# Loads for the later stages issued behind head group 3's stack loads instead of head group 1's, in an eight-core transformer layer

## The chip, the cores and the metric

One Trainium2 chip (trn2), all 8 cores. Each core takes one of the 8 batch elements and runs the same program, with no exchange between cores. The metric is device microseconds of the slowest core for one execution.

## The reference

One layer, for x of shape (8, 512, 256) in float32:

```
Q, K, V = x Wq^T, x Wk^T, x Wv^T                  16 heads; 16 + 16 columns of Q and K (two branches), 32 of V
A1, A2  = causal softmax of Q1 K1^T / 4 and of Q2 K2^T / 4
O       = (A1 - lam A2) V                         lam per head, from lq1, lk1, lq2, lk2
O       = O / rms(O) * rms_scale * 0.2            rms over the 32 columns of a head
x1      = layernorm(x + O Wo^T)
xn, sn  = rmsnorm(x1), rmsnorm(slot_embeds)       8 experts, 128 slots each
logits  = xn sn^T;  dispatch = softmax over tokens;  combine = softmax over all 1024 slots
eo_e    = gelu(dispatch_e^T xn W1_e + b1_e) W2_e + b2_e
out     = layernorm(x1 + combine eo)
```

## The kernel before

Everything of a core's batch element stays in SBUF. The program has two parts: attention (about the first 160 us of the profiled execution) and the mixture of experts behind it.

**Attention.** The 16 heads are worked in order, 4 to a head group (group 0 is heads 0 to 3, up to group 3). The five engines and SyncE (SP) each walk one list, `ORDER`, built by `attention_order` (L78 to L144), and each picks the steps that are its own, so each engine works strictly in that order. For each group and for b = 0 (queries) and 1 (keys):

- the steps Q0, Q1, Q2, QK are the projection on TensorE (L506);
- QH is ScalarE's copy of the high part out of PSUM into a staging buffer (L756). There are two staging buffers; the n-th projection (n = 2 x group + b) uses buffer n mod 2. From n = 2 on, ScalarE first waits at L753 until the stores of projection n - 2 have left that buffer (`stage_out`);
- QL is VectorE's low part into the same buffer (L950, L953). Then SP stores both halves to a scratch tensor in HBM, `qk_scr` (L458; two issues of 256 KB for one projection).

Behind the stores for b = 1, SP calls `load_stack` twice (L434 to L449): it waits for the stores of that projection, and for groups 2 and 3 also until the scores of the last head of the group two before have been made (L439), since the two pairs of stack buffers take turns. Then it loads the query stack (4 issues, 768 KB) and the key stack (4 issues, 768 KB) from `qk_scr`. A group's first score step waits for all of its stack loads (L528).

The projections of groups 0 and 1 are made before the first head. Those of groups 2 and 3 lie between the steps of heads 1 to 5; below they are called by their QH: (2,0), (2,1), (3,0), (3,1). (3,0) is the first of them whose buffer was used by another of them, (2,0). In `ORDER`, ScalarE comes to QH of (3,0) right behind its first exponential of head 4:

```
E4,0 T2,0 QH3,0 S4,4 E4,1 T2,1 CR3,0 QL3,0 Q03,1 S5,0 E4,2 ...
```

For each head, S are the score matmuls (L533) with the causal mask added (L543), E the row maximum on VectorE (L990, L994) and the exponential on ScalarE (L773), CR, CW, CD the weighting of branch 2 (VectorE L1004, L1009, L1015; GpSimd L873), T the transposes (L558), TE their copies out of PSUM (ScalarE L781, VectorE L1000), PV the product with V (L579). The normalisation of a group's output is MS (TensorE, L591), MR, RW, RT, RX. MS of group 0 comes in head 10; before it TensorE waits until five loads have landed (L589), and in the same step MR GpSimd waits for the same five (L898) before it scales the output weights (L899) and takes a power for the normalisation (L903):

```
L588  if a == 0:
L589      pe.wait_ge(late_in, 16 * 5)
```

**The moved loads** (L463 to L471) are nine issues on SP's queue, made once, behind the stack loads of group 1: `w_o` (output weights, 512 KB), `rms_col`, `head_mean`, `x_res` (x, 512 KB) and `gamma`, which all count on `late_in`; the biases `b1_sb` and `b2_sb` (32 KB and 1024 KB, counted on `b_in`); and the two weight matrices of expert 0 (1024 KB each, counted on `w_in[0]`). Together they are 4.2 MB. Who needs them: the five of `late_in` MS and MR of group 0 as above; `x_res` also the residual steps WR (L606) at the end of attention, `gamma` the layernorm (L1065); the biases and the expert's weights the mixture of experts (L679, L819, L836, L1126).

The weights of experts 1 to 7 (L475 to L482) are issued by SP only once the scores of all heads are done (L474).

**Mixture of experts.** Logits, dispatch, the eight experts and the combination follow another list, `MIX`, which the change does not touch.

Of the kernel before, what the change touches and what calls it, by code (L numbers as in the profile page):

```python
# [69 lines left out]
W_SLOTS, W_EARLY, W_STACKS = 5, 1, 3  # L70
# [94 lines left out]
def layer(nc, t, out):  # L165
    ctx = ExitStack()
    with ctx:
        def sem(name):
            return ctx.enter_context(nc.semaphore(name))

        def place(name, shape, at, dt=F32):
            size = (2 if dt is BF16 else 4) * int(np.prod(shape[1:]))
            end = at + (size + 31) // 32 * 32
            assert end <= nc.sbuf_usable_end, (name, end)
            return nc.alloc_sbuf_tensor_at(name, shape, dt, offset=at), end
# [3 lines left out]
        def keep(name, shape, dt=F32):  # L179
            tensor, top[0] = place(name, shape, top[0], dt)  # L180
            return tensor
# [3 lines left out]
        gamma = keep("gamma", [P, D])  # L185
        x_res = keep("x_res", [P, NT, D])
        sn_at = top[0]
        sn_t = keep("sn_t", [P, DC, E * S])
        w_o = keep("w_o", [P, HG, D])
        rms_col = keep("rms_col", [P, 1])  # L190
        head_mean = keep("head_mean", [P, GH])
        on = keep("on", [P, HG, N])
        b1_sb = keep("b1_sb", [P, E, HC])
        b2_sb = keep("b2_sb", [P, E, D])
# [17 lines left out]
        w1_sb, w2_sb, w2_lo = [], [], []  # L212
# [33 lines left out]
        a = base  # L246
        for k in range(AT_SLOTS - 3, AT_SLOTS):
            tensor, a = place(f"attn_t{k}", [P, PAIRS], a)
# [3 lines left out]
        slot_raw, a = place("slot_raw", [P, E, D], top[0] - 4 * PAIRS * (2 * (P_SLOTS - 1) + AT_SLOTS - 3))  # L252
        slot_n, a = place("slot_n", [P, E, D], a)
        slot_gamma, a = place("slot_gamma", [P, D], a)
        lam_in, a = place("lam_in", [P, 2, 2, H, DH], a)
        lam_dot, a = place("lam_dot", [P, 2, H], a)
# [79 lines left out]
        def s_seq(h, u):  # L336
            return NU * h + u
# [3 lines left out]
        w_in = [sem(f"w_in{e}") for e in range(E)]  # L341
# [84 lines left out]
        with nc.Block() as block:  # L426

            @block.sync
            def _(sp):
                sp.dma_start(w_qk[:, 0], t["w_qk"][:, 0]).then_inc(first_in, 16)  # L430
                sp.dma_start(w_qk[:, 1:], t["w_qk"][:, 1:]).then_inc(qk_in, 16)
                sp.dma_start(mask[:], t["mask"]).then_inc(mask_in, 16)

                def load_stack(hg, b):  # L434
                    n = 2 * hg + b
                    sp.wait_ge(stage_out[n % 2], 32 * (n // 2 + 1))
                    if hg >= 2:

                        sp.wait_ge(scores_ready, s_seq(GH * (hg - 1) - 1, NU - 1) + 1)  # L439
                    else:  # L440

                        sp.wait_ge(stacks_zero[b], hg + 1)
                    view = qk_scr[hg, b].rearrange("h m r n -> m r h n")
                    for m in range(2):
                        for k, parts in STACK_PARTS[b]:
                            rows = slice(64 * m + DH * k, 64 * m + DH * (k + parts.stop - parts.start))
                            stack = (q_stack[hg % 2][rows, m], k_stack[hg % 2][rows])[b]
                            sp.dma_start(stack.bitcast(F32), view[m, DH * parts.start:DH * parts.stop])\
                                .then_inc(stack_in[hg % 2], 16)  # L449

                for kind, a, b in ORDER:
                    if kind != "QL":
                        continue

                    n = 2 * a + b
                    for part, made in enumerate((qk_hi, staged)):
                        sp.wait_ge(made, n + 1)
                        sp.dma_start(qk_scr[a, b].rearrange("h m (l r) n -> l (h m) r n", l=2)[part],  # L458
                                     stage[n % 2][:, part, :].bitcast(F32)).then_inc(stage_out[n % 2], 16)
                    if b == 1:  # L460
                        for k in range(2):
                            load_stack(a, k)
                    if (a, b) == (1, 1):  # L463

                        for dst, name, s in ((w_o, "w_o", late_in), (rms_col, "rms_col", late_in),
                                             (head_mean, "head_mean", late_in), (x_res, "x", late_in),
                                             (gamma, "gamma", late_in), (b1_sb, "b1", b_in), (b2_sb, "b2", b_in)):
                            sp.dma_start(dst[:], t[name]).then_inc(s, 16)
                        for e in range(W_EARLY):
                            sp.dma_start(w1_sb[e][:], t["w1"][e]).then_inc(w_in[e], 16)  # L470
                            sp.dma_start(w2_sb[e][:], t["w2"][e]).then_inc(w_in[e], 16)  # L471


                sp.wait_ge(scores_ready, NU * H)  # L474
                for e in range(W_EARLY, E):  # L475
                    if e == W_EARLY + W_STACKS:

                        sp.wait_ge(sl_ready, 2 * DC)
                    if e >= W_SLOTS:
                        sp.wait_ge(eo_ready, e - W_SLOTS + 1)  # L480
                    sp.dma_start(w1_sb[e % W_SLOTS][:], t["w1"][e]).then_inc(w_in[e], 16)
                    sp.dma_start(w2_sb[e % W_SLOTS][:], t["w2"][e]).then_inc(w_in[e], 16)  # L482
                for qt in range(NT):
                    sp.wait_ge(ln_done, qt + 1)
                    sp.dma_start(out[P * qt:P * qt + P, :], x_res[:, qt, :]).then_inc(out_stored, 16)
                sp.wait_ge(out_stored, 16 * NT)
# [724 lines left out]
```

## Time and profile before

| | |
|---|---|
| time, median of 3 runs | 269.29 us (269.16 to 269.30) |
| the profiled execution's own time | 269.57 us |
| its slowest core's span (core 5) | 267.8 us |
| spans of the 8 cores | 264.1 to 267.8 us |
| busy on core 5: TensorE / VectorE / ScalarE / GpSimd | 226.6 / 196.8 / 158.1 / 73.8 us |
| moved by DMA on core 5 | 34.27 MB, of which 31.17 MB on SP's queue |

The trace has every instruction of every core with its start, its length, the time that its engine stood idle before it, and what ended that idle time. Times in rows are microseconds from the start of that core's span, except where ns is written. A row `xN` merges N instructions. DMA rows of SP and ScalarE (SPq, ACTq) show the issue; the landing is given apart. The clock is the share of full speed that was granted to TensorE in a stretch (1.00 is 2.4 GHz, 0.50 is 1.2 GHz). A row for a stretch A:B has, in this order, its length, the busy time of TensorE's matmuls and of its weight loads, of VectorE, ScalarE and GpSimd (each with its count of instructions), the granted clock, the mean busy share of the 16 DMA engines, and GB/s.

### The profile page before, as it was taken

To read this page: it belongs to the slowest core of one execution; us is meant where nothing else is said; L and a number is where in the kernel's file an instruction comes from. 1 tells how busy PE (TensorE), PEld (TensorE's weight loads), DVE (VectorE), ACT (ScalarE), POOL (GpSimd) and SP (SyncE) were. 2 spreads that over 40 slices of the span, in tenths; PEclk is the share of its full clock that TensorE was granted. 3 is DMA by queue.
4 is the path that set the end of the run, shared out by engine and by line. 5 is a ranking of instruction groups with operands and counts; after the bars stand their busy time and mean duration, and the time that the engine had idled before them with its cause. 6 is when DMAs were issued, how large, how long until landed. Compare 5 with 4: busy or idle time off the path is not lost.

```text
span 267.8 us, 4390 instructions; the slowest of 8 cores (264.1 to 267.8 us)
## 1 busy us (share of the span) xinstructions
PE 226.6 (85%) x1560; PEld 182.6 (68%) x1560; DVE 196.8 (73%) x410; ACT 158.1 (59%) x446; POOL 73.8 (28%) x97
## 2 busy tenths in 40 slices
PE   0896488995989887987999877998999799999990
PEld 0752256773766666665678665777999799899990
DVE  2164468882687888899784457785799999999955
ACT  1103367782798878787875214784856399795100
POOL 5018001110122323842265128000000029094003
PEclk9998956998699999999999997999999999999996
DMA  6979779996950930000049950000049798000002
GB/s 171 306 225 187 126 202 156 315 346 196 169 173 7 175 61 2 1 1 2 0 143 310 306 188 1 0 0 2 0 130 302 214 308 296 11 0 0 2 1 78
DMA packets 10966, 34.27 MB, mean 128 GB/s; under 512 B 1600, under 2 KB 2624, under 8 KB 8640
## 3 DMA queue, kind: packets, MB, share of 16 engines
q1 hardware_dynamic: 10080, 31.17, 43.7%
q10 hardware_dynamic: 864, 2.82, 3.2%
q8 instruction: 12, 0.20, 0.3%
q14 instruction: 10, 0.08, 0.1%
HBM read 29.26 MB, written 4.72 MB: 127 GB/s over the span
## 4 chain that ended last, share of the span: by engine, by line
PE 39%; DVE 30%; DMA 15%; ACT 10%; issue 3%; POOL 2%; SPq 0%; POOLq 0%; DVEq 0%; ACTq 0%
DMA qk_scr<-stage 9%; PE psum L558 8%; ACT prob L773 6%; DVE w_lo L1120 5%; PE psum L533 4%; PE psum L506 4%; DMA k_stack<-qk_scr 3%; PE psum L579 3%; DVE h_hi L1112 3%; DVE max_run L1124 3%; DVE h_lo L1113 2%; DMA x_t<-in_x_t 2%; DVE neg_max L994 2%; DVE logits L1143 2%; PE psum L614 2%
## 5 line engine op out<-in xcount | busy, mean ns | idle before, releaser
L773 ACT ACTIVATE prob<-psum,neg_max 128x512 f32<-128x512 f32 (+3 forms) x128 | 66.6, 538 | 19.3 <-DVE neg_max L994 12.9
L533 PE MATMUL psum<-k_stack,q_stack 128*128 128x512 f32 (+3 forms) x128 | 42.3, 405 | 14.8 <-ACT prob L773 12.6
L994 DVE TENSOR_REDUCE neg_max<-psum 128x1 f32<-128x384 f32 (+1 forms) x96 | 44.1, 500 | 6.3 <-PE psum L543 5.5
L558 PE MATMUL psum<-ident,prob 128*128 128x128 f32 x320 | 43.2, 276 | 0.0
L533 PEld LDWEIGHTS psum<-k_stack,q_stack 128*128 128x128 f32 x128 | 23.0, 208 | 27.9 <-ACT prob L773 22.8
L873 POOL TENSOR_TENSOR prob<-prob,weight 128x128 f32<-128x128 f32 (+1 forms) x32 | 15.9, 517 | 79.5 <-DVE weight L1009 79.5
L558 PEld LDWEIGHTS psum<-ident,prob 128*128 128x128 f32 x320 | 36.2, 143 | 0.8 <-issue 0.4
L689 PE MATMUL psum<-slots_t,w 128*128 128x128 f32 x256 | 30.0, 275 | 0.9 <-ACT slots_t L817 0.9
L689 PEld LDWEIGHTS psum<-slots_t,w 128*128 128x128 f32 x256 | 29.3, 192 | 1.2 <-issue 1.1
L773 ACT ACTIVATION_READ_ACCUMULATOR prob<-psum,neg_max 128x1 f32 x128 | 27.5, 215 | 0.0
L506 PE MATMUL psum<-x_t,w_qk 128*128 128x256 f32 x64 | 21.0, 456 | 7.4 <-DMA x_t<-in_x_t 7.4
L543 PE MATMUL psum<-mask_b,ident_b 128*128 128x256 bf16 (+1 forms) x80 | 22.5, 281 | 0.0
L845 ACT ACTIVATE w_hi<-w 128x1024 fp32r<-128x1024 f32 x16 | 16.1, 1058 | 9.6 <-PE psum L702 7.4
L1120 DVE TENSOR_TENSOR w_lo<-w,w_hi 128x1024 fp32r<-128x1024 f32 x16 | 21.4, 1380 | 0.2 <-ACT w_hi L845 0.2
L827 ACT ACTIVATE h_sb<-psum,b_sb 128x128 f32<-128x128 f32 x64 | 17.9, 374 | 5.5 <-PE psum L689 5.5
L700 PE MATMUL psum<-w_hi,h_hi 128*128 128x256 f32 x64 | 18.8, 293 | 0.7 <-DVE h_lo L1113 0.6
L506 PEld LDWEIGHTS psum<-x_t,w_qk 128*128 128x128 f32 x64 | 13.4, 235 | 8.6 <-DMA x_t<-in_x_t 7.4
L781 ACT ACTIVATE attn_t<-psum 128x512 f32<-128x512 f32 (+1 forms) x33 | 16.5, 502 | 3.3 <-PE psum L558 3.3
L701 PE MATMUL psum<-w_lo,h_hi 128*128 128x256 f32 x64 | 18.1, 283 | 0.0
L702 PE MATMUL psum<-w_hi,h_lo 128*128 128x256 f32 x64 | 18.1, 282 | 0.0
L756 ACT ACTIVATE stage<-psum 128x512 fp32r<-128x512 f32 x8 | 4.8, 604 | 22.1 <-DMA qk_scr<-stage 13.2
L1000 DVE COPY attn_t<-psum 128x512 f32<-128x512 f32 x15 | 10.3, 686 | 9.4 <-PE psum L558 9.4
(139 smaller groups left out, 461.1 us busy)
## 6 DMA issues: line engine op xcount, KB each, us to landing
w<-in_w SPq DMA_DIRECT2D x16, 1024.0 KB, 9.2
qk_scr<-stage SPq DMA_DIRECT2D x16, 256.0 KB
q_stack<-qk_scr SPq DMA_DIRECT2D x8, 256.0 KB, 5.6
k_stack<-qk_scr SPq DMA_DIRECT2D x8, 256.0 KB, 7.0
slot_raw<-in_slot ACTq DMA_DIRECT2D x1, 1024.0 KB, 12.1
q_stack<-qk_scr SPq DMA_DIRECT2D x8, 128.0 KB, 4.6
k_stack<-qk_scr SPq DMA_DIRECT2D x8, 128.0 KB, 7.5
b_sb<-in_b SPq DMA_DIRECT2D x1, 1024.0 KB, 12.3
```

Source lines behind the costliest of these rows:

```text
L506: last = mm(misc_bank(n)[:, cols], w_qk[:, a, b, c, :], x_t[:, c, cols], start=c == 0, stop=c == DC - 1)
L533: mm(s_bank(n)[:, col:col + KEYS[qt]], q_stack[hg % 2][:, branch, a % GH, P * qt:P * qt + P], k_stack[hg % 2][:, a % GH, 0:KEYS[qt]], star ...
L543: mm(out, ident_b[:], mask_b[:, 0:blocks, :], start=False, stop=True, skip_group_check=True)\
L558: last = mm(t_bank(n)[:, col + P * (qt - j):col + P * (qt - j) + P], prob[a % P_SLOTS][:, branch, P_COL[qt] + P * j:P_COL[qt] + P * j + P] ...
L689: last = mm(h_bank(n)[:, S * q:S * q + S], w1_sb[k][:, c, P * hc:P * hc + P], slots_t[:, c, S * e:S * e + S], start=c == 0, stop=c == DC - 1)
L700: mm(eo_bank(e), hi, w2_hi[e % 2][:, hc, :], start=hc == 0, stop=False)
L701: mm(eo_bank(e), hi, w2_lo[k][:, hc, :], start=False, stop=False)
L702: last = mm(eo_bank(e), lo, w2_hi[e % 2][:, hc, :], start=False, stop=hc == HC - 1)
L773: last = ac(prob[a % P_SLOTS][:, branch, P_COL[qt]:P_COL[qt] + KEYS[qt]], s_bank(n)[:, col:col + KEYS[qt]], ACT.Exp, scale=-1.0, bias=neg_ ...
L827: last = ac(h_sb[e % 2][:, hc, :], h_bank(n)[:, S * q:S * q + S], ACT.Gelu, bias=b1_sb[:, e, hc:hc + 1])
L994: last = v.tensor_reduce(neg_max[:, a, branch, qt:qt + 1], s_bank(n)[:, col:col + KEYS[qt]], AX.X, ALU.min)
L1120: v.tensor_tensor(w2_lo[e % W_SLOTS][:, 4 * k:4 * k + 4, :], w2, w2_hi[e % 2][:, 4 * k:4 * k + 4, :].bitcast(F32), ALU.subtract).then_inc( ...
```

## The change

SP issues the nine loads once the whole of `ORDER` is through, that is behind the stack loads of group 3, and before it waits for the scores of all heads. Nothing else differs: the same loads, sizes, destinations and semaphores.

```diff
@@ block.sync, in the loop over ORDER
                     if b == 1:
                         for k in range(2):
                             load_stack(a, k)
-                    if (a, b) == (1, 1):
-                        for dst, name, s in ((w_o, "w_o", late_in), (rms_col, "rms_col", late_in),
-                                             (head_mean, "head_mean", late_in), (x_res, "x", late_in),
-                                             (gamma, "gamma", late_in), (b1_sb, "b1", b_in), (b2_sb, "b2", b_in)):
-                            sp.dma_start(dst[:], t[name]).then_inc(s, 16)
-                        for e in range(W_EARLY):
-                            sp.dma_start(w1_sb[e][:], t["w1"][e]).then_inc(w_in[e], 16)
-                            sp.dma_start(w2_sb[e][:], t["w2"][e]).then_inc(w_in[e], 16)
+
+                for dst, name, s in ((w_o, "w_o", late_in), (rms_col, "rms_col", late_in),
+                                     (head_mean, "head_mean", late_in), (x_res, "x", late_in),
+                                     (gamma, "gamma", late_in), (b1_sb, "b1", b_in), (b2_sb, "b2", b_in)):
+                    sp.dma_start(dst[:], t[name]).then_inc(s, 16)
+                for e in range(W_EARLY):
+                    sp.dma_start(w1_sb[e][:], t["w1"][e]).then_inc(w_in[e], 16)
+                    sp.dma_start(w2_sb[e][:], t["w2"][e]).then_inc(w_in[e], 16)
                 sp.wait_ge(scores_ready, NU * H)
```

## Rows read from the trace of the kernel before

**Rows 1.** Spans and mean granted clock of the cores.
```profile
core 0: 264.2 us, clock 0.955
core 1: 267.7 us, clock 0.948
core 2: 267.4 us, clock 0.961
...
core 4: 267.6 us, clock 0.953
core 5: 267.8 us, clock 0.947
```

**Rows 2.** Core 5, ScalarE in order of time: QH of (2,0), (3,0) and (3,1).
```profile
47.23 0.60 ACT L756 ACTIVATE stage<-psum 128x512 fp32r<-128x512 f32 x1 [1.23 <-PE psum L506]
...
64.24 0.60 ACT L756 ACTIVATE stage<-psum 128x512 fp32r<-128x512 f32 x1 [4.04 <-DMA qk_scr<-stage]
...
71.82 0.60 ACT L756 ACTIVATE stage<-psum 128x512 fp32r<-128x512 f32 x1 [1.05 <-PE psum L506]
```

**Rows 3.** Core 5, SP's issues in order of time.
```profile
35.74 1.72 SPq L448 DMA_DIRECT2D q_stack<-qk_scr  x4
...
42.20 0.43 SPq L468 DMA_DIRECT2D gamma<-in_gamma  x1
...
44.10 2.12 SPq L471 DMA_DIRECT2D w<-in_w  x1
47.86 7.78 SPq L458 DMA_DIRECT2D qk_scr<-stage  x4
...
86.32 2.38 SPq L448 DMA_DIRECT2D q_stack<-qk_scr  x4
```

**Rows 4.** Core 5, busy time, clock, DMA share and GB/s in three stretches.
```profile
47.70:54.10 6.40, 6.36 (x44) 4.86 (x43) 5.44 (x13) 5.41 (x21) 0.97 (x2) 1.00 1.02 352
...
60.20:64.70 4.50, 2.27 (x19) 1.82 (x17) 0.00 (x0) 0.46 (x1) 0.00 (x0) 1.00 0.53 204
64.70:72.30 7.60, 6.62 (x21) 4.74 (x22) 5.44 (x13) 5.56 (x20) 1.45 (x4) 0.55 0.99 175
```

**Rows 5.** Core 0, ScalarE: QH of (2,0) and of (3,1).
```profile
49.57 0.60 ACT L756 ACTIVATE stage<-psum 128x512 fp32r<-128x512 f32 x1 [2.84 <-PE psum L506]
...
68.89 0.65 ACT L756 ACTIVATE stage<-psum 128x512 fp32r<-128x512 f32 x1
```

**Rows 6.** Core 1, ScalarE: QH of (2,0) and (3,1); then TensorE's MS of group 0.
```profile
49.76 0.60 ACT L756 ACTIVATE stage<-psum 128x512 fp32r<-128x512 f32 x1 [2.32 <-PE psum L506]
...
70.02 0.65 ACT L756 ACTIVATE stage<-psum 128x512 fp32r<-128x512 f32 x1
...
105.26 1.01 PE L591 MATMUL psum<-head_mean,o_sq 128*128 128x4 f32 x8
```

**Rows 7.** Core 2, then core 4: QH of (2,0) and (3,1); core 2's MS between.
```profile
49.88 0.60 ACT L756 ACTIVATE stage<-psum 128x512 fp32r<-128x512 f32 x1 [2.26 <-PE psum L506]
...
71.06 0.65 ACT L756 ACTIVATE stage<-psum 128x512 fp32r<-128x512 f32 x1
...
104.73 1.01 PE L591 MATMUL psum<-head_mean,o_sq 128*128 128x4 f32 x8
...
50.04 0.60 ACT L756 ACTIVATE stage<-psum 128x512 fp32r<-128x512 f32 x1 [1.50 <-PE psum L506]
...
71.73 0.60 ACT L756 ACTIVATE stage<-psum 128x512 fp32r<-128x512 f32 x1 [0.70 <-PE psum L506]
```

**Rows 8.** Core 5: GpSimd's scaling of `w_o`, then TensorE's MS of group 0.
```profile
104.70 1.12 POOL L899 TENSOR_SCALAR w_o<-w_o,rms_col 128x1024 f32<-128x1024 f32 x1
...
105.46 1.01 PE L591 MATMUL psum<-head_mean,o_sq 128*128 128x4 f32 x8
```

**Rows 9.** Core 5, DMA issues with size and us from issue to landing.
```profile
gamma<-in_gamma SPq DMA_DIRECT2D x1, 128.0 KB, 10.7
```

**Rows 10.** Core 1, busy time and clock behind the four QH (columns as in rows 4).
```profile
72.00:80.00 8.00, 6.39 (x37) 4.23 (x36) 5.73 (x17) 7.36 (x27) 1.94 (x4) 0.79 0.59 169
```

## The prediction, made before the changed kernel was run

> **What bounds the kernel now.** I began with the view of all cores, since the time is that of the slowest. Four cores stand within 0.4 us of each other, core 0 is 3.6 us ahead [rows 1]. All run one program, so the next question is where they part, and the chain of waits of core 5 says it: among the engine work it holds two long pieces of stores into `qk_scr`, one in the prologue, which the change does not touch, and one that ends in head 4. Then I read ScalarE around the second piece in order of time. QH of (3,0) starts at 64.24 after 4.04 us of idle time that a store ended [rows 2]: the staging buffer still held the stores of (2,0). These were issued from 47.86 on, behind the nine loads of 4.2 MB, the last of which was issued by 46.22 [rows 3]. So 16.4 us passed from the first store's issue until both had landed, and the DMA engines were full with 352 GB/s in the first part of that [rows 4]. I read it as the stores waiting their turn behind the bulk loads. ScalarE works in order, so with it stood VectorE (0.00 us busy in 4.5 us) and TensorE after 2.27 us of work; and when they resumed, TensorE had 0.55 of its clock in the 7.6 us that followed [rows 4], and QH of (3,1) waited 1.05 us for a projection matmul [rows 2].
>
> The reader should see two things: the stall is on the path of every engine, and it is not the same on every core.
>
> **What the change removes.** Core 0 shows the four QH without a wait for a store: from QH of (2,0) to QH of (3,1) it takes 68.89 - 49.57 = 19.32 us [rows 5]. That is the pace without the stall. What another core takes beyond it is its loss, slow clock included:
> - core 5: 71.82 - 47.23 - 19.32 = 5.27 us [rows 2];
> - core 4: 71.73 - 50.04 - 19.32 = 2.37 us, core 2: 71.06 - 49.88 - 19.32 = 1.86 us [rows 7];
> - core 1: 70.02 - 49.76 - 19.32 = 0.94 us [rows 6].
>
> The loss is large where the core came early and small where it came late: the end of the stall is set by the DMA queues, and it hides how unequal the cores are. With the loads gone, the stores of (2,0) have only group 1's stack loads ahead of them, which were issued from 35.74 on and all before the first of the nine [rows 3]. I take the whole loss away on every core, because ScalarE comes to QH of (3,0) at 64.24 - 4.04 = 60.2 us [rows 2], 12.3 us after the stores were issued at 47.86 [rows 3]. A landing up to 12.3 us after the issue leaves nothing of the wait, against 16.4 us now behind 4.2 MB.
>
> Everything behind follows at the same distance, since the rest of the program waits for engines or for loads that are themselves issued on engine progress. What is left of each core's span is then [rows 1]: core 0 264.2 (nothing to lose), core 1 267.7 - 0.9 = 266.7, core 2 267.4 - 1.9 = 265.5, core 4 267.6 - 2.4 = 265.2, core 5 267.8 - 5.3 = 262.5. The three that are not shown end earlier than core 2 as it is. So the path that sets the end passes from core 5 to core 1 or 2, and of 5.3 us that core 5 gains only 1.1 (to core 1) or 2.3 us (to core 2) count.
>
> **Core 1's slow stretch.** From QH of (3,1) to MS of group 0 core 1 takes 105.26 - 70.02 = 35.24 us [rows 6], core 5 105.46 - 71.82 = 33.64 us [rows 2, 8]. The 1.60 us go with a clock of 0.79 between 72 and 80 us on core 1 [rows 10]; ahead of it TensorE had only short gaps, and so had core 2, without a slow stretch. The rows do not show why it fell on core 1. The change shifts every core in time, so I allow that the 1.60 us vanish from core 1, and that they appear on another. If it stays on the core that comes last, the gain is 1.1 us; if not, 2.3 us. Either is as likely, and I take the middle: **1.7 us**.
>
> **What the change adds and moves.** No instruction is added. The nine issues move past, on SP's queue: the stores and stack loads of groups 2 and 3, and the waits among them. At the new place nothing stands behind them but the wait for all scores, so their issue time costs nothing, as long as heads 12 to 15 cover it; GpSimd's and ScalarE's queues issue none of them. The stores and stack loads of group 2 come earlier, and their readers (head 8) are far behind, so that gives nothing.
>
> What can be late next are the moved loads. Group 3's stack loads were issued at 86.32 [rows 3], when head 7's scores were done; GpSimd scaled `w_o` at 104.70, 18.4 us later, and MS started at 105.46, 19.1 us later [rows 8]. Both distances shift as one. The five loads land how long after the first stack load? Now, behind group 1, `gamma` was issued at 42.20 and landed 10.7 us later [rows 3, 9], at 52.9, which is 17.2 us after the first issue of group 1's stack loads at 35.74 [rows 3]. Group 3's stack loads are as large, so I expect the fifth load after 17.2 us or a little less: 1.2 us before GpSimd, 1.9 us before TensorE. **Cost 0**, hidden behind heads 8 to 10. Core 5 is where it took longest. If the cover goes by x us, TensorE stands x us at MS with the rest of head 10 and all behind it, and at worst x is on the path. The biases, expert 0's weights and x itself are first wanted at the end of attention or later, tens of microseconds on.
>
> Could 4.2 MB beside heads 8 to 10 slow the engines? While the same loads ran at 352 GB/s, TensorE was busy 6.36 of 6.40 us at clock 1.00 [rows 4], which is one head. I set 0. Nothing speaks for a gain; the 0.04 us that TensorE left free there are what the loads can have cost it, some 0.1 us over the three heads beside which they come to lie.
>
> **The sum.** In the profiled execution 269.57 us, of which 1.8 lie outside the span: 269.57 - 1.7 = 267.9 us. The median of the runs stands 0.28 us below the profiled one, so I predict **267.6 us**.
>
> A rule that speaks against the change: the Trainium skill, DMA: Bandwidth & Descriptors, section Rules for kernel authors, says to issue a DMA early, compute, and wait for its semaphore late. By it, moving loads back gains nothing, and their slack at MS falls from 105.46 - 52.9 = 52.6 us to 1.9 us [rows 3, 8, 9]. The trace shows the other side of it: the early loads stood ahead of urgent stores.
>
> **Rivals.**
> 1. **The loads come late to MS** (slower). The place is TensorE's wait ahead of MS and GpSimd's ahead of the scaling, in head 10. For it: only 1.2 to 1.9 us of slack, all cores loading at once. Against it: core 5's 17.2 us include a gap in the stack loads' issue that group 3 does not have. From 1.9 + 1.7 = 3.6 us beyond 17.2, that is a landing over 20.8 us after the first stack load, the kernel is slower; at 5 us beyond, it ends 3.1 - 1.7 = 1.4 us later: 270.7 us. Chance 0.05.
> 2. **The gain is eaten by the slow clock** (no change). Core 4 comes to (2,0) last, at 50.04 [rows 7]; with a slow stretch of 1.6 us as core 1 has, and a slower way from MS to the end (267.4 - 104.73 = 162.7 us on core 2 against 267.8 - 105.46 = 162.3 us on core 5 [rows 1, 7, 8], so 0.4 us), it ends at 265.2 + 1.6 + 0.4 = 267.2, 0.6 us below now: 268.7 us, at the edge of what can be told; any later coming to (2,0) makes it no change, 268.7 to 269.3 us. Chance 0.12.
> 3. **All of core 5's loss counts**: 269.29 - 5.27 = 264.0 us. For it: core 5 is the slowest. Against it: core 0 has no stall and ends at 264.2, so nothing under 264.2 + 1.8 - 0.28 = 265.7 us can come of this, and cores 1 and 2 lose only 0.9 and 1.9 us. Something between 265.7 and 266.4 us needs the late cores to come earlier as well. Chance 0.04.
> 4. That the change does not do what it says, the stores still waiting for something else, would leave 269.3 us; the queue has nothing else of that size ahead. Its chance is inside that of rival 2.
>
> **How the numbers follow.** My forecast has 0.79. Its two ends are 269.29 - 2.3 = 267.0 and 269.29 - 1.1 = 268.2. The range reaches down to 266.4 (late cores coming 0.6 us earlier at (2,0), where the cores shown differ by 2.8 us) and up to 269.0, to take in rival 2. Measurement can tell about 0.2% here, 0.54 us: faster is below 268.75, slower above 269.83. Faster: forecast and rival 3, 0.83; same 0.12; slower 0.05.
>
> **What would show it.** Right: no wait of QH (3,0) for a store on any core; 19.3 us from QH of (2,0) to QH of (3,1) on all cores; the stores of (2,0) landed within 12 us; core 5 no longer last, the last core one that came late to (2,0); MS and the scaling of `w_o` without a wait for a DMA. Wrong: a wait ahead of L591 or L899 that a DMA ends; QH of (3,0) or (3,1) still waiting for a store; a span of the slowest core that falls by 5 us, or by nothing with the stall gone.

## The result and the profile after

Over nine runs of each kernel in turn the changed kernel took 267.67 us (median; the kernel before beside it 269.64 us). The ratio is 0.9914, 95% interval [0.9888, 0.9939], that is 0.9% or 2.3 us (1.6 to 3.0) faster. Ratios here leave out runs in which one die was disturbed, so they aren't the quotients of medians. The profiled execution took 267.87 us, 1.70 us less than the profiled one before.

Lines behind the change stand two lower: QH is L754, the first matmul of MS L589, the scaling of `w_o` L897.

Spans of the changed kernel's cores, which answer to [rows 1]:

```profile
core 0: 262.5 us, clock 0.966
core 1: 265.4 us, clock 0.948
core 2: 263.1 us, clock 0.966
...
core 4: 262.1 us, clock 0.959
core 5: 264.8 us, clock 0.960
core 6: 266.1 us, clock 0.961
```

Cores 0, 2, 4 and 5 fell by 1.7, 4.3, 5.5 and 3.0 us; core 6 rose by 2.0 us, to the end of the list. To see why, go to its ScalarE in order of time, QH of (2,0), (2,1), (3,0) and (3,1), which answer to [rows 2, 5]:

```profile
51.48 0.60 ACT L754 ACTIVATE stage<-psum 128x512 fp32r<-128x512 f32 x1 [2.66 <-PE psum L504]
57.85 0.65 ACT L754 ACTIVATE stage<-psum 128x512 fp32r<-128x512 f32 x1
64.28 0.65 ACT L754 ACTIVATE stage<-psum 128x512 fp32r<-128x512 f32 x1
70.70 0.65 ACT L754 ACTIVATE stage<-psum 128x512 fp32r<-128x512 f32 x1
```

The wait that a store ended at QH of (3,0) is gone, here and on all eight cores. From (2,0) to (3,1) core 6 takes 70.70 - 51.48 = 19.22 us, the eight cores 19.20 to 19.26. But core 6 came to (2,0) at 51.48, 2.2 us later than its fellow of the same number before and 1.4 us later than any core then. SP's queue on core 6 shows what became of the stores and where the nine loads went [rows 3]:

```profile
52.10 7.77 SPq L458 DMA_DIRECT2D qk_scr<-stage  x4
59.98 2.59 SPq L448 DMA_DIRECT2D q_stack<-qk_scr  x4
65.17 2.94 SPq L448 DMA_DIRECT2D k_stack<-qk_scr  x4
...
85.24 2.34 SPq L448 DMA_DIRECT2D q_stack<-qk_scr  x4
...
89.52 0.43 SPq L468 DMA_DIRECT2D w_o<-in_w_o  x1
...
91.41 0.43 SPq L468 DMA_DIRECT2D gamma<-in_gamma  x1
...
93.32 0.43 SPq L471 DMA_DIRECT2D w<-in_w  x1
```

Group 2's first stack load, which waits for the stores of (2,0), goes out 7.9 us after them (59.98 against 52.10); on core 5 of before it was 16.4 us. The same row holds the stores of (2,1), as a row merges neighbours. SP came to that wait only at 59.87, behind the last of them (52.10 + 7.77), and did not stand there, so 7.9 us is the most that the stores can have taken. `gamma`, the fifth of the loads that MS wants, was issued at 91.41; from the view of its tile:

```profile
L468 SPq DMA_DIRECT2D gamma<-in_gamma x1: 434/434/434, 91.4 to 91.4; - x1
...
DMA to landing us min/median/max: 9.4/9.4/9.4
```

So it was there at 100.8, before the two that want it, GpSimd's scaling and TensorE's MS on core 6, which answer to [rows 8] and have no idle time in front:

```profile
103.62 1.13 POOL L897 TENSOR_SCALAR w_o<-w_o,rms_col 128x1024 f32<-128x1024 f32 x1
...
104.38 1.01 PE L589 MATMUL psum<-head_mean,o_sq 128*128 128x4 f32 x8
```

And the stretches of core 6 in which core 5 of before stood still and then ran at 0.55 of its clock [rows 4]:

```profile
60.20:64.70 4.50, 4.35 (x28) 3.02 (x27) 3.92 (x10) 4.50 (x17) 0.97 (x2) 1.00 0.76 203
64.70:72.30 7.60, 7.45 (x54) 5.91 (x52) 6.21 (x15) 6.33 (x22) 1.45 (x4) 1.00 0.85 155
```

VectorE is busy 3.92 of 4.50 us there and TensorE holds its full clock.

What became of the gain, in means over the eight cores of the two profiles: from (2,0) to (3,1) 21.18 us before (70.29 - 49.11) and 19.22 after (67.94 - 48.72), 1.96 us less; coming to (2,0) 0.39 us earlier, which the change does not touch.

### The profile page after: what moved, and what is told of

Read it like the earlier page. It is cut to its first block, busy times and chain, and to the rows that moved or that the text cites. A ratio compares the mean times of both kernels' runs of the same rounds, so it can differ in the third digit from the quotient of the medians.

```text
span 266.1 us, 4390 instructions; the slowest of 8 cores (262.1 to 266.1 us)
## 1 busy us (share of the span) xinstructions
PE 224.4 (84%) x1560; PEld 181.1 (68%) x1560; DVE 195.6 (74%) x410; ACT 158.0 (59%) x446; POOL 73.9 (28%) x97
## 4 chain that ended last, share of the span: by engine, by line
PE 38%; DVE 31%; ACT 14%; DMA 10%; issue 4%; POOL 2%; SPq 0%; POOLq 0%; DVEq 0%; ACTq 0%
ACT prob L771 9%; PE psum L556 7%; DVE w_lo L1118 5%; PE psum L531 4%; DMA qk_scr<-stage 4%; DMA x_t<-in_x_t 3%; PE psum L504 3%; PE psum L577 3%; DMA k_stack<-qk_scr 3%; DVE neg_max L992 3%; DVE h_hi L1110 3%; DVE max_run L1122 3%; DVE h_lo L1111 2%; DVE logits L1141 2%; PE psum L612 2%
## 5 line engine op out<-in xcount | busy, mean ns | idle before, releaser
L771 ACT ACTIVATE prob<-psum,neg_max 128x512 f32<-128x512 f32 (+3 forms) x128 | 66.8, 539 | 19.2 <-DVE neg_max L992 12.8
L531 PE MATMUL psum<-k_stack,q_stack 128*128 128x512 f32 (+3 forms) x128 | 40.1, 386 | 14.0 <-ACT prob L771 11.9
L531 PEld LDWEIGHTS psum<-k_stack,q_stack 128*128 128x128 f32 x128 | 21.5, 197 | 26.6 <-ACT prob L771 21.9
L556 PEld LDWEIGHTS psum<-ident,prob 128*128 128x128 f32 x320 | 35.6, 141 | 0.9 <-issue 0.4
L541 PE MATMUL psum<-mask_b,ident_b 128*128 128x256 bf16 (+1 forms) x80 | 21.4, 268 | 0.0
L754 ACT ACTIVATE stage<-psum 128x512 fp32r<-128x512 f32 x8 | 4.9, 616 | 20.8 <-PE psum L504 10.6
```

The source lines that it names most:

```text
L531: mm(s_bank(n)[:, col:col + KEYS[qt]], q_stack[hg % 2][:, branch, a % GH, P * qt:P * qt + P], k_stack[hg % 2][:, a % GH, 0:KEYS[qt]], star ...
L541: mm(out, ident_b[:], mask_b[:, 0:blocks, :], start=False, stop=True, skip_group_check=True)\
L556: last = mm(t_bank(n)[:, col + P * (qt - j):col + P * (qt - j) + P], prob[a % P_SLOTS][:, branch, P_COL[qt] + P * j:P_COL[qt] + P * j + P] ...
L771: last = ac(prob[a % P_SLOTS][:, branch, P_COL[qt]:P_COL[qt] + KEYS[qt]], s_bank(n)[:, col:col + KEYS[qt]], ACT.Exp, scale=-1.0, bias=neg_ ...
```

## The experiments

All kernels keep the reference's computation. Every run is compared with the kernel before on the same chip.

**1. Only the bulk moved.** Biases and expert 0's weights (3104 KB) go behind group 3; the five loads that MS wants (1154 KB) stay.

```diff
                                              (head_mean, "head_mean", late_in), (x_res, "x", late_in),
-                                             (gamma, "gamma", late_in), (b1_sb, "b1", b_in), (b2_sb, "b2", b_in)):
+                                             (gamma, "gamma", late_in)):
                             sp.dma_start(dst[:], t[name]).then_inc(s, 16)
...
+                for dst, name, s in ((b1_sb, "b1", b_in), (b2_sb, "b2", b_in)):
+                    sp.dma_start(dst[:], t[name]).then_inc(s, 16)
```

> Of the nine loads only the five that MS and the scaling of w_o need (1.2 MB) stay behind group 1; the biases and expert 0's weights (3.1 MB) go behind group 3. Theory: the stores of (2,0) have 1.2 MB ahead of them and land about 48.5 + (1.2 + 0.5) / 0.3 = 54 us, well ahead of QH of (3,0) at 60 to 63; no core waits there, 19.2 to 19.3 us from QH of (2,0) to QH of (3,1) on all cores, and the time is that of the change, ratio 0.989 to 0.994 (266.5 to 268 us). The five have landed some 50 us ahead of MS. Rival (the gain of the change comes from moving the loads to heads 8 to 10 as such, or any bulk load ahead of the stores does the harm): between the two kernels, ratio 0.995 to 1.0.

Measured: ratio 0.9889 [0.9836, 0.9942]. None of the four QH waits for a store, and from (2,0) to (3,1) all cores take 19.2 us, although 1154 KB still stand ahead of the stores of (2,0): on core 0 these were issued at 48.04 and `gamma`, the fifth load, landed at 51.8. It is not that anything stands ahead, but how much.

**2. All nine behind group 2 instead of group 3.**

```diff
-                    if (a, b) == (1, 1):
+                    if (a, b) == (2, 1):
```

> All nine loads behind the stack loads of group 2, so ahead of the stores of (3,0) and (3,1) but behind those of (2,0) and (2,1). Theory (only the stores whose staging buffer is needed again matter, and after (3,1) none is): no wait of QH of (3,0) or (3,1) for a store, and the time of the change, ratio 0.989 to 0.995. The loads land before 80 us, with some 20 us to spare at MS. Rival (stores behind bulk loads cost wherever they are, here through the stack loads of group 3, which wait for them): group 3's stack loads issued more than 10 us later than with the change, a wait ahead of head 12 and ratio 0.997 or more.

Measured: 0.9932 [0.9895, 0.9968], no wait at QH of (3,0) or (3,1). Group 3's stack loads went out at 83.4 to 88.3 us, against 81.2 to 85.2 in the changed kernel: 3.6 us later on the mean, since SP waited for stores that stood behind the bulk loads. Nobody yet waits for these stack loads.

**3. The loads where they were, but more staging buffers.** (3,0) and (3,1) get buffers of their own, in memory that is not yet in use, so ScalarE has no store to wait for.

```diff
+        stage += [place(f"stage{k + 2}", [P, 2, N], on_at + 8 * N * k, F32R)[0] for k in range(2)]
+        S_BUF = (0, 1, 0, 1, 0, 1, 2, 3)
...
-                        if n >= 2:
-                            act.wait_ge(stage_out[n % 2], 32 * (n // 2))
+                        if s_use(n) > 1:
+                            act.wait_ge(stage_out[S_BUF[n]], 32 * (s_use(n) - 1))
```

> The loads at the place of before; instead (3,0) and (3,1) get staging buffers of their own (in memory that is written only from head 11 on), so their QH needs no store to have landed. The stores of (2,0) still wait behind 4.2 MB. Theory (the path from the loads to the time goes through the reuse of the staging buffer alone): no wait of QH of (3,0), 19.2 to 19.3 us from QH of (2,0) to QH of (3,1), and the time of the change, ratio 0.989 to 0.995, although the stack loads of group 2 are still issued at 62 to 65 us. Rival (the loads harm heads 2 to 5 also in another way, or the late stack loads of group 2 do): ratio 0.996 to 1.0, with a wait of another kind in heads 4 to 8.

Measured: 0.9913 [0.9878, 0.9948], what the change gave, with the nine loads at their old place. The stores still landed late (group 2's stack loads out at 61.5 to 64.4 us), yet QH's pace was 19.2 us on all cores. So, as far as that interval tells, the whole gain is that one wait, and not the transfers' time in itself.

**4. One MB more ahead of the stores**, in the kernel before: a further weight matrix of 1024 KB, into memory that is overwritten later. (A version with 1.5 MB more gave no result.)

```diff
+                        sp.dma_start(on[:].rearrange("p a n -> p (a n)"), t["w1"][1].rearrange("p c h -> p (c h)")).then_inc(more_in, 16)
```

> The kernel before with one further load of 1.0 MB (data that nothing uses) directly behind the nine, so that 5.2 instead of 4.2 MB stand ahead of the stores of (2,0). It goes into the tensor of the normalised outputs, which is first written in head 11; VectorE waits for it there. Theory (the stores of (2,0) wait their turn behind the bulk loads, at some 300 GB/s: 4.7 MB from about 48.5 to 64.2 us on core 5): 1.0 MB more makes them land about 3.3 us later, QH of (3,0) starts at 65 to 69 us on every core and waits 3 to 8 us for a store on every core, and the time rises by 2.5 to 5 us, ratio to before 1.009 to 1.019. Rival (the stores are late for another reason, and the loads only happen to run then): QH of (3,0) at 62 to 65 us as before, ratio 0.998 to 1.002.

Measured: 1.0109 [1.0036, 1.0181]. The waits of QH (3,0) are 3.3 to 6.3 us, on the mean 4.5 (before: none shown to 4.04, mean 1.5). Of these 3.0 us, 0.5 are there because the cores came to (2,0) earlier in this profile (48.60 us on the mean, 49.11 before). The end of the stall, QH of (3,0), moved from 63.55 to 66.07 us on the mean: 2.5 us for 1.05 million bytes, that is 415 GB/s. Core 0 moved 414 GB/s from 50 to 54 us; the 352 of [rows 4] are a mean that takes in a slower start. ScalarE on core 0, (2,0) to (3,0):

```profile
46.90 0.60 ACT L758 ACTIVATE stage<-psum 128x512 fp32r<-128x512 f32 x1 [1.30 <-PE psum L508]
53.28 0.65 ACT L758 ACTIVATE stage<-psum 128x512 fp32r<-128x512 f32 x1
66.17 0.60 ACT L758 ACTIVATE stage<-psum 128x512 fp32r<-128x512 f32 x1 [6.30 <-DMA qk_scr<-stage]
```

**5. The loads held back**: in the changed kernel the nine are issued only when head 10's scores are done.

```diff
+                sp.wait_ge(scores_ready, s_seq(10, NU - 1) + 1)
                 for dst, name, s in ((w_o, "w_o", late_in), (rms_col, "rms_col", late_in),
```

> The changed kernel, but SP issues the nine loads only once the scores of head 10 are done, about 18.1 us behind the first stack load of group 3 and 1.0 us ahead of MS of group 0. Theory (the loads are free only because they land ahead of MS): the five land 5 to 6 us after their issue, TensorE waits 3.5 to 5.5 us ahead of MS for a DMA, nothing takes that up later, and the time is 2.5 to 5 us over the changed kernel, ratio to before 1.000 to 1.010. Rival (heads 10 and 11 have slack that takes the wait up, since scores are made three steps ahead): the wait is there, but the time stays within 1 us of the changed kernel, ratio 0.990 to 0.995.

Measured: 1.0281 [1.0199, 1.0362]. TensorE now waits 5.9 to 7.9 us at MS, longer than I expected, and the time rose by 3.7% (10 us) over the changed kernel, far more than I expected. GpSimd and TensorE on core 6:

```profile
110.14 1.12 POOL L897 TENSOR_SCALAR w_o<-w_o,rms_col 128x1024 f32<-128x1024 f32 x1 [8.36 <-DMA gamma<-in_gamma]
...
110.19 1.84 PE L589 MATMUL psum<-head_mean,o_sq 128*128 128x4 f32 x8 [7.37 <-DMA gamma<-in_gamma]
```

The stretches of core 6 while TensorE stands, and the two of 10 us behind:

```profile
102.80:110.19 7.39, 0.02 (x2) 0.04 (x1) 1.75 (x4) 1.61 (x8) 0.05 (x1) 0.80 0.89 235
110.20:120.20 10.00, 10.00 (x58) 7.38 (x58) 3.60 (x11) 4.25 (x14) 6.89 (x6) 0.64 0.80 265
120.20:130.20 10.00, 8.83 (x76) 6.59 (x74) 9.60 (x22) 7.48 (x26) 2.70 (x5) 1.00 0.01 2
```

After standing for 7.37 us TensorE has 0.64 of its clock in the next 10 us, and gets 58 matmuls done where the changed kernel, at clock 1.00, does 75 in the 10 us from 104.4. From MS to the end core 6 takes 275.1 - 110.19 = 164.9 us, against 266.1 - 104.38 = 161.7. So the wait costs itself and 3.2 us more; on the mean of the eight cores the wait is 6.8 us and the rest 2.9 us longer. The place of rival 1 is real; the change stays clear of it.

**6. The changed kernel once more**, beside the last two and the next, expected thus:

> The changed kernel once more, on the chip of the other runs of this set, to compare them with. No wait of QH of (3,0) or (3,1) for a store on any core, ratio to before 0.989 to 0.994.

Measured: 0.9906 [0.9862, 0.995], and no wait for a store at QH of (3,0) or (3,1).

**7. The cores' unequal coming to (2,0).** Now that the stall is gone, the last core in the changed kernel's profile is the one that is late at (2,0), 4.1 us behind the first. My first idea was that the loads at the start of the program make them unequal, so in the changed kernel the others wait for the two that the first matmul needs:

```diff
                 sp.dma_start(w_qk[:, 0], t["w_qk"][:, 0]).then_inc(first_in, 16)
+                sp.wait_ge(first_in, 32)
...
                     act.dma_start(dst[:], t[name]).then_inc(s, 16)
+                    if name == "x_t":
+                        act.wait_ge(first_in, 32)
```

> The changed kernel, but SP and ScalarE issue the prologue's further loads (the other projection weights, V's weights, slots, mask and identity: 2.3 MB) only once the first projection's input and weights (0.75 MB) have landed. Theory (urgent transfers should not share the queues with bulk ones that are not urgent; the last core is now the one whose first matmul comes last, at 9.7 us on core 6 against 7.8 on core 4): the first projection starts at 4 to 6 us on all cores, QH of (2,0) 1 to 3 us earlier, and the time falls another 1 to 3 us, ratio to before 0.979 to 0.987. Rival (the prologue is bound by the sum of its transfers: the stores and stack loads of group 0 then stand behind the delayed loads): QH of (2,0) as now or later, ratio 0.989 to 1.0.

Measured: 1.0017 [0.9981, 1.0052], the gain lost. The first matmul did come earlier (at 5.99 to 7.67 us, against 7.73 to 9.73), but the first score matmul came at 36.13 us on the mean instead of 34.04, and QH of (2,0) as late as 53.59. The bulk loads that were held back now went out beside the first stores. ScalarE on core 7, QH of (1,0) and (1,1):

```profile
23.09 0.60 ACT L757 ACTIVATE stage<-psum 128x512 fp32r<-128x512 f32 x1 [8.74 <-DMA qk_scr<-stage]
25.99 0.60 ACT L757 ACTIVATE stage<-psum 128x512 fp32r<-128x512 f32 x1 [2.30 <-DMA qk_scr<-stage]
```

In the changed kernel the wait of (1,0) is 2.8 to 5.0 us. But this stall did not come last: (1,1) starts at 22.1 to 26.0 us here and at 22.9 to 26.6 in the changed kernel. What held the first scores shows on core 7 in VectorE, then in TensorE:

```profile
20.79 0.23 DVE L961 CAST ident_b<-ident 128x128 bf16<-128x128 f32 x1 [5.71 <-DMA ident<-in_ident]
...
27.47 3.53 DVE L971 TENSOR_SCALAR slot_sq<-slot_sq 128x8 f32<-128x8 f32 x1 [0.16 <-DVE stage L954]
...
34.68 3.64 PE L521 MATMUL psum<-ident,slot_n 128*128 128x128 f32 x16 [4.30 <-DVE slot_n L975]
37.98 0.77 PE L532 MATMUL psum<-k_stack,q_stack 128*128 128x512 f32 x1
```

`ident` is one of the loads that were held back. VectorE waits 3.3 to 6.1 us for it on the eight cores (at most 1.3 in the changed kernel), so all its steps for the slots come later, and TensorE waits 4.3 to 5.4 us for `slot_n` (at most 2.6). So this is above all a load that came late for its reader, as in experiment 5.

**8. The lambda inputs.** A 512 KB load of theirs goes out beside the first stores too. I moved it behind the last copy of V, and with it, since they must come later than the load, the two steps that use it, LD (VectorE) and LA (ScalarE):

```diff
-    at(0, 2, "LD", 0, 0)
-    at(0, 4, "LA", 0, 0)
+    at(0, 4, "LD", 0, 0)
+    at(1, 1, "LA", 0, 0)
...
-                        if n == 2:
-
-                            act.wait_ge(staged, 2)
-                            act.dma_start(lam_in[:], t["lam_in"]).then_inc(lam_in_s, 16)
...
+                        if (kind, a) == ("VE", NT - 1):
+                            act.dma_start(lam_in[:], t["lam_in"]).then_inc(lam_in_s, 16)
```

> The changed kernel, but ScalarE issues the load of lambda's inputs (512 KB) behind the last copy of V instead of beside the stores of (0,1), and their use moves from head 0 to the end of head 0 and head 1. It takes a bulk load that is first needed at some 36 us off the stores of (0,1), which ScalarE waits for at 23 to 27 us. Theory (the same as of the change): the stores of (0,1) land up to 1.5 us earlier, the first score matmul of group 0 starts at 31.5 to 35 us instead of 32.7 to 36.3, QH of (2,0) 0.5 to 1.5 us earlier on the last core, ratio to before 0.983 to 0.990. Rival (what sets the prologue is the small packets of the stores and stack loads, or the slots' transposes): the first score matmul and QH of (2,0) as in the changed kernel, ratio 0.989 to 0.995.

Measured: 0.9808 [0.9774, 0.9842], clearly below the changed kernel. But two things were moved at once. So each alone (the first part of that diff, the rest of it):

> The kernel after the change, with only the two steps that use the lambda inputs moved later, LD from (0, 2) to (0, 4) and LA from (0, 4) to (1, 1); their 512 KB load stays beside the stores of (0, 1). Theory (the load delays the stores behind it on the DMA engines): nothing is won without moving it; QH of (1, 1) stays at about 22.9 to 26.6 us with a store wait of 3.9 to 6.8 us, and the ratio to the kernel before is 0.988 to 0.994. Rival (VectorE's LD step, some 1.3 us ahead of the first head's work, is what counted in the run where both were moved): the ratio is 0.979 to 0.986 and the store wait is as in the kernel after, so that the gain shows behind it.

> The kernel after the change, with only the 512 KB load of the lambda inputs moved, from beside the stores of (0, 1) to behind the last copy of V; LD and LA stay at (0, 2) and (0, 4). Theory (the load delays the stores behind it): QH of (1, 1) at 22 to 23 us with a store wait of 2.5 to 3.5 us on all cores, QH of (2, 0) at 45 to 48 us. The ratio to the kernel before is 0.979 to 0.986 if LD's wait for the load delays nothing; LD now stands close behind the load in VectorE's order, so that a wait of 1 to 4 us there can take part of it back (0.985 to 0.992). Rival (the use counted): the ratio is 0.988 to 0.994 although the store wait is short, without a wait in VectorE.

My theory fell. The use alone gave 0.9821 [0.9752, 0.9891], though the store waits of (1,1) stayed at 4.6 to 6.5 us. The load alone shortened those waits to 2.3 to 3.6 us and brought QH of (1,1) to 21.5 to 23.5 us, yet the first score matmul (means 33.96 us and 34.04 in the changed kernel) and QH of (2,0) (means 48.69 and 48.72) did not move; it has no ratio on record. What counts lies between the first scores and QH of (2,0): 14.0 to 15.2 us in the changed kernel, 11.9 to 13.0 with the use moved. The changed kernel, core 2, in order of time:

```profile
35.97 0.68 DVE L977 TENSOR_TENSOR lam_in<-lam_in 128x512 f32<-128x512 f32 x1
36.68 0.69 DVE L978 TENSOR_REDUCE lam_dot<-lam_in 128x32 f32<-128x512 f32 x1
...
38.06 0.58 ACT L771 ACTIVATE prob<-psum,neg_max 128x384 f32<-128x384 f32 x1 [0.88 <-DVE neg_max L992]
...
39.14 0.50 PE L531 MATMUL psum<-k_stack,q_stack 128*128 128x384 f32 x2 [1.33 <-ACT prob L771]
...
40.15 0.18 DVE L981 TENSOR_TENSOR neg_lam<-lam_dot 128x16 f32<-128x16 f32 x1 [1.52 <-ACT lam_dot L763]
...
41.16 0.69 ACT L771 ACTIVATE prob<-psum,neg_max 128x512 f32<-128x512 f32 x1 [1.05 <-DVE neg_max L992]
...
41.99 0.80 PE L531 MATMUL psum<-k_stack,q_stack 128*128 128x256 f32 x2 [1.31 <-ACT prob L771]
...
45.75 1.17 PE L504 MATMUL psum<-x_t,w_qk 128*128 128x256 f32 x2
...
48.43 0.60 ACT L754 ACTIVATE stage<-psum 128x512 fp32r<-128x512 f32 x1 [2.43 <-PE psum L504]
```

LD's 1.4 us stand ahead of maxima that ScalarE's exponentials wait for, LA's answer holds VectorE for 1.52 us, TensorE then stands 1.33 and 1.31 us, and the projection matmuls that follow take 1.17 us a pair. With the use moved, core 2 again:

```profile
44.02 0.65 PE L504 MATMUL psum<-x_t,w_qk 128*128 128x256 f32 x2
...
45.99 0.60 ACT L754 ACTIVATE stage<-psum 128x512 fp32r<-128x512 f32 x1
```

The pair takes 0.65 us and QH of (2,0) waits for nothing. How the 2.4 us divide between the gaps and the clock is not shown. With the use moved TensorE had half its clock on this core too, only earlier:

```profile
38.00:40.00 2.00, 2.00 (x6) 1.26 (x7) 1.97 (x4) 1.64 (x9) 0.00 (x0) 0.50 1.03 199
```

It took 12.0 us from the first scores to QH of (2,0) all the same, and core 6, which kept 1.00 throughout, 11.9.

**9. The same edit on the kernel before, and once more on the changed one**, on one chip. This tests a sentence of the prediction: that the queues set the end of the stall, whenever a core comes to it.

> The kernel before (nine loads behind group 1's stack loads), with LD moved from (0, 2) to (0, 4) and LA from (0, 4) to (1, 1): every core comes to QH of (2, 0) some 2.4 us earlier than in the kernel before, at 45 to 47.5 us. Theory of the prediction (the end of the stall is set by the DMA queue, and an earlier ScalarE only waits longer for it): QH of (3, 0) is still at 62 to 64.7 us, with a wait of 2.5 to 5 us for a store on nearly every core; the ratio to the kernel before is 0.995 to 1.005, so that the 1% that the same edit gave on the changed kernel is lost here. Rival (the stores are issued earlier and so land earlier; the two gains add): QH of (3, 0) at 59.5 to 62.3 us, waits of 0 to 2 us as before, and a ratio of 0.988 to 0.993.

> The changed kernel with LD and LA moved later, the same kernel as the run with that edit alone, beside the one above on the same chip and in more rounds. Theory (VectorE's lambda steps made ScalarE and TensorE wait in head 0, and the projection matmuls then ran at half clock): QH of (2, 0) at 45.4 to 47.2 us with no wait for a projection matmul on most cores, and a ratio to the kernel before of 0.979 to 0.986. Rival (that run was a lucky one): 0.988 to 0.994, as the changed kernel.

Measured: 0.9848 [0.9809, 0.9887] on the changed kernel, and 1.0008 [0.9983, 1.0032] on the kernel before: the same edit is worth some 2 us behind the change and nothing without it. In the kernel before, cores with the edit came to (2,0) at 45.99 us on the mean, 3.1 us earlier than without (49.11), but to (3,0) at 62.71 against 63.55 and to (3,1) at 70.03 against 70.29. Core 3, ScalarE, (2,0) to (3,0):

```profile
46.50 0.60 ACT L756 ACTIVATE stage<-psum 128x512 fp32r<-128x512 f32 x1
52.88 0.65 ACT L756 ACTIVATE stage<-psum 128x512 fp32r<-128x512 f32 x1
63.99 0.60 ACT L756 ACTIVATE stage<-psum 128x512 fp32r<-128x512 f32 x1 [4.53 <-DMA qk_scr<-stage]
```

Every core waits 2.75 to 4.53 us there. This version of the changed kernel beats both: against 0.9914 for the change alone it gives 0.982 to 0.985.

## Why the prediction was right, and where it was not

- **The stall and its cause: right.** No core waits at (3,0), and the stores have landed at most 7.9 us after their issue (it allowed 12). Experiment 3 shows that the wait is all of the gain, within its interval; experiment 4 shows the price of bytes ahead, 2.5 us for 1.05 MB. The stores and the loads share SP's queue. The Trainium skill, DMA: Bandwidth & Descriptors, section Queues, rings and completion order, says that on each DMA engine descriptors are consumed in ring order; that the stores land the later the more bytes stand ahead of them agrees with it.
- **The queue sets the end of the stall: right in the main**, shown by experiment 9: 3.1 us earlier at (2,0) made (3,0) 0.8 us earlier. That is also why 5.3 us on core 5 were worth only a part.
- **The reference of 19.32 us: 0.1 too long.** The pace without the stall is 19.20 to 19.26 us. Core 0 of before had itself been held a little: its (3,0) came 62.52 - 49.57 = 12.95 us after (2,0), against 12.80 on core 6 now, and its idle column showed nothing. But SP's stack load that waits for the same stores went out in the same instant, 62.52, so a wait of a tenth can hide there.
- **Which core ends: missed.** I named core 1 at 266.7 or core 2 at 265.5 us; core 6 ended, at 266.1. It was 264.1 before with 0.3 us to lose (68.81 - 49.27 - 19.22), and came to (2,0) 2.2 us later: 264.1 - 0.3 + 2.2 = 266.0. The step that failed is taking each core's coming to (2,0) from the one profile before; it moves by 2 to 3 us from run to run (core 4 50.04 to 47.69, core 5 47.23 to 50.26). Only the form held here, that the last core is one that comes late to (2,0), and not always: in the profile of experiment 1 core 0 ended last, though it came first to (2,0), at 47.41, as it had the slow stretch.
- **Core 1's slow stretch: half right.** It stayed on core 1 (103.00 - 67.76 = 35.24 us from (3,1) to MS, as in [rows 6]), yet did not cost, as core 1 was not last. So neither end, 1.1 or 2.3 us, came about by its own cause.
- **The size: 1.7 us taken, 1.70 us in the two profiled executions, 2.3 us (1.6 to 3.0) by the ratio.** The first agreement is partly luck, by the point above. The mean loss that the same arithmetic gives for all eight cores is 1.86 us, or 1.96 with a pace of 19.22; both lie inside the interval of the ratio, as 1.7 does.
- **The moved loads cost nothing: right.** The fifth landed 15.6 us after the first stack load on core 6 (100.8 - 85.24) and 16.4 at worst, on core 5; I allowed 17.2. From (3,1) to MS seven cores take 33.67 to 33.71 us, against 33.63 to 33.67 before on the cores without the slow stretch, so heads 8 to 10 beside the 4.2 MB lost some hundredths of a us.
- **The price in rival 1: too low.** It said that x us of lateness cost at worst x. Experiment 5 shows 7.4 us of wait on core 6 costing 10.6: 3.2 come later, while TensorE is at 0.64 of its clock. The rival did not happen, with 2.7 us to spare ahead of TensorE even on core 5 (100.4 against 103.14).
- **Rival 2, a gain eaten by slow clock, did not come about.** Its ingredients were there (a slow stretch on one core, a core coming later to (2,0)), on different cores.
- **The rule to issue a DMA early.** The Trainium skill, DMA: Bandwidth & Descriptors, section Rules for kernel authors, says to issue a DMA early, compute, and wait late. Experiment 5, where loads issued 12 us later cost 10 us, bears it out. In the kernel before, early loads cost 2.3 us instead, because an urgent store stood behind them. Both hold: early enough for their reader, and behind whatever is wanted sooner.

## What to carry to other kernels

A bulk load on the queue of urgent transfers costs its bytes over the queue's rate to whoever waits behind it; look for the place where nothing urgent follows, and check the distance to its first reader by rows. Where several cores stall on the same shared limit, the stall hides how unequal they are: subtract each core's own loss, and then expect the end to be set by whichever comes late to that place or meets a slow stretch behind it, which one profile can't name. An edit that is worth nothing ahead of such a stall can be worth something once the stall is gone, here 0.7 to 0.9%, so try it again then.

## What was not expected of the hardware

- A wait of TensorE costs more than its length when the clock falls with it: 7.4 us of standing at MS were followed by 10 us at 0.64 of the clock and cost 10.6 us. In head 0 it is less plain: the changed kernel has gaps of 1.3 us and then 0.50 of the clock on all eight cores; of the sixteen core profiles of the two runs without the first of these gaps (the use moved), eleven had the half clock too and five kept 1.00 from 36 us on.
- A step of VectorE of 0.17 us (L971 in experiment 7) took 2.75 to 3.65 us on all eight cores there. Each time it ended within 0.1 us of GpSimd's clearing of the stack buffers; in the changed kernel it began over 0.1 us ahead of that end on two cores only, and took 0.52 and 1.53 us there. Why is not shown.
- Some cores, not always the same, lose about 1.6 us between (3,1) and MS in a stretch at lower clock: core 1 in the profiles of both kernels, core 0 in experiment 1, cores 1 and 3 in experiment 2 (1.3 and 1.6 us), four cores in experiment 4, none in experiments 3 and 9. What puts it there stays open.
- What makes the cores come unequally to (2,0), 47.4 to 51.5 us, stays open too: experiment 7 made it worse, and with the lambda steps moved the cores still differ, 45.4 to 47.1 and 44.9 to 47.6 us in two profiles.
